# Strided attention beside a gated feed-forward layer: the last eight output groups in PSUM banks of their own, summed over seven pairs beside the last pair's division

### What does this kernel compute?

```python
def _layernorm(x, axis=-1, eps=1e-5):
    m = jnp.mean(x, axis=axis, keepdims=True)
    v = jnp.var(x, axis=axis, keepdims=True)
    return (x - m) / jnp.sqrt(v + eps)

# attention: 16 heads of 64; x is (8, 4096, 1024), one sequence for each core
def _strided_allowed(S):
    i = jnp.arange(S)[:, None]
    j = jnp.arange(S)[None, :]
    return (j % STRIDE == 0) | (jnp.abs(i - j) <= LOCAL)      # STRIDE 4, LOCAL 8
q = (x @ q_w).reshape(B, S, NH, D).transpose(0, 2, 1, 3)
k = (x @ k_w).reshape(B, S, NH, D).transpose(0, 2, 1, 3)
v = (x @ v_w).reshape(B, S, NH, D).transpose(0, 2, 1, 3)
q = q * jax.nn.sigmoid(unity_scale)
scores = jnp.einsum('bhqd,bhkd->bhqk', q, k) / jnp.sqrt(jnp.asarray(D, x.dtype))
scores = jnp.where(allowed, scores, -jnp.inf)
attn = jax.nn.softmax(scores, axis=-1)
out = jnp.einsum('bhqk,bhkd->bhqd', attn, v)
out = out.transpose(0, 2, 1, 3).reshape(B, S, H)
return out @ o_w + o_b

# feed-forward branch
xr = mu_r * x + (1.0 - mu_r) * x_prev
xk = mu_k * x + (1.0 - mu_k) * x_prev
r = jax.nn.sigmoid(jnp.einsum('btc,dc->btd', xr, W_r))
k_act = jnp.square(jax.nn.relu(jnp.einsum('btc,dc->btd', xk, W_k)))
out = r * jnp.einsum('btc,dc->btd', k_act, W_v)

# layer
xn = _layernorm(x, axis=-1)
x = x + attn(xn) + ffn(xn)
```

### What was edited?

Each of the last eight output groups is given a bank: 6, 7, 0, 1, 2 and 3 for the first six, 4 and 5 for the last two. TensorE sums the first six over seven of the eight pairs as soon as those are divided, then waits for the last pair's division and adds that pair to each of the six, and then does the last two groups over all pairs. VectorE reads the groups in the same order as before, from the new banks. The number of matmuls stays the same.

```diff
--- before.py
+++ after.py
@@ -181,6 +181,11 @@
                 return "o", t, n - o_fill(t, 0)
 
     NFILL = 16 * NT
+
+
+
+    def fill_bank(n):
+        return 6 + n % 2 if n < NFILL - 8 else (6, 7, 0, 1, 2, 3, 4, 5)[n - NFILL + 8]
 
     def tile_fills(t):
         first = q_fill(t + 1, 0) if t < NT - 1 else o_fill(t - 1, 0)
@@ -469,13 +474,13 @@
             what, t, j = fill_of(n)
             v.wait_ge(fill_ps, n + 1)
             if what == "q":
-                v.tensor_scalar(qT[t % 2][:, j * 512:(j + 1) * 512], bank(6 + n % 2), qscale, None,
+                v.tensor_scalar(qT[t % 2][:, j * 512:(j + 1) * 512], bank(fill_bank(n)), qscale, None,
                                 ALU.mult).then_inc(fill_evac, 1)
             else:
                 f, half = divmod(j, 2)
                 v.wait_ge(y2_ld[f], 16 * (t + 1))
                 yh = yio[f][:, half * 512:(half + 1) * 512]
-                v.tensor_tensor(yh, bank(6 + n % 2), yh, ALU.add).then_inc(fill_evac, 1)
+                v.tensor_tensor(yh, bank(fill_bank(n)), yh, ALU.add).then_inc(fill_evac, 1)
 
         def take_weighed(p):
             v.wait_ge(av_ps, p + 1)
@@ -781,9 +786,27 @@
                         weigh_band(p)
                 if k >= 1:
                     next(beside, None)
-        for j in range(8):
-            for _ in fill(o_fill(NT - 1, j)):
-                pass
+
+        def last_output(j, pairs):
+
+            f, half = divmod(j, 2)
+            for i in pairs:
+                inst = pe.matmul(bank(fill_bank(NFILL - 8 + j)),
+                                 attnT[(NT - 1) % 2][:, i * 512 + f * 128: i * 512 + (f + 1) * 128],
+                                 wo[:, i * 1024 + half * 512: i * 1024 + (half + 1) * 512],
+                                 start=(i == 0), stop=(i == 7))
+            return inst
+
+        pe.wait_ge(attn_done, 2 * (NPAIR - 1))
+        pe.wait_ge(fill_evac, NFILL - 8)
+        for j in range(6):
+            last_output(j, range(7))
+        pe.wait_ge(attn_done, 2 * NPAIR)
+        for j in range(6):
+            last_output(j, (7,)).then_inc(fill_ps, 1)
+        pe.wait_ge(av_evac, 2 * NPAIR)
+        for j in (6, 7):
+            last_output(j, range(8)).then_inc(fill_ps, 1)
 
     with nc.Block() as block:
         @block.sync
```

### What does the profiler show before the change?

The page is one execution under the profiler, slowest core; times in us unless marked ns, Lnnn a source line. Parts: engine busy times, 40 slices in busy tenths (PEclk is TensorE's granted clock), DMA queues, the critical chain, the costliest instruction groups (busy, mean ns, idle before and its releaser), DMA issues.

```text
span 1399.6 us, 20687 instructions; the slowest of 8 cores (1393.5 to 1399.6 us)
## 1 busy us (share of the span) xinstructions
PE 1302.8 (93%) x6912; PEld 523.5 (37%) x6912; DVE 641.5 (46%) x965; ACT 878.5 (63%) x1168; POOL 127.7 (9%) x112
## 2 busy tenths in 40 slices
PE   2569999999999999996999999999999999999995
PEld 1234444444444444442333333333333333333332
DVE  6522838383838383442334444333344444333432
ACT  1222424242424242421999999999999999999991
POOL 3101111111212021121000000000000000000000
PEclk9889999999999999998999999999999999999998
DMA  8993424242525152653505014140141421402111
GB/s 193 187 172 105 163 87 181 84 184 78 189 73 195 59 209 78 145 184 113 106 1 153 31 56 128 61 152 31 46 138 46 126 73 46 137 31 91 61 46 75
DMA packets 58396, 151.09 MB, mean 108 GB/s; under 512 B 4420, under 2 KB 22852, under 8 KB 56248
## 3 DMA queue, kind: packets, MB, share of 16 engines
q1 hardware_dynamic: 40760, 101.53, 22.8%
q0 software_dynamic: 17536, 48.24, 13.2%
HBM read 106.76 MB, written 57.67 MB: 117 GB/s over the span
## 4 chain that ended last, share of the span: by engine, by line
PE 81%; ACT 7%; DMA 6%; issue 2%; another core or an unknown queue 1%; DVE 1%; POOL 1%; SPq 0%; ACTq 0%; DVEq 0%; POOLq 0%
PE ps L618 37%; PE ps L731 16%; PE ps L723 10%; PE ps L692 7%; PE ps L679 7%; ACT W L598 6%; DMA W<-v_w 3%; PE ps L745 1%; DMA B<-x 1%; PE ps L716 1%; PE ps L609 1%; DMA y_scr<-B 1%; ACT W L595 1%; DMA B<-xnT_scr 0%
## 5 line engine op out<-in xcount | busy, mean ns | idle before, releaser
L598 ACT ACTIVATE W<-ps 128x1024 bf16<-128x1024 f32 x512 | 501.8, 1025 | 15.4 <-PE ps L723 7.4
L618 PE MATMUL ps<-W,B 128*128 128x512 bf16 x1536 | 339.9, 383 | 29.4 <-DMA W<-v_w 14.1
L731 PE MATMUL ps<-W,vs 128*128 128x512 bf16 x1024 | 309.9, 384 | 1.5 <-ACT W L598 1.5
L618 PE MATMUL ps<-B,W 128*128 128x512 bf16 x1024 | 228.0, 381 | 5.4 <-DMA W<-k_w 5.4
L618 PEld LDWEIGHTS ps<-W,B 128*128 128x128 bf16 x1536 | 150.6, 98 | 213.3 <-issue 38.4
L484 DVE COPY W<-ps 128x512 f32<-128x512 f32 x64 | 44.3, 692 | 381.9 <-PE ps L731 381.9
L679 PE MATMUL ps<-B,W 128*128 128x512 bf16 x512 | 151.7, 389 | 9.6 <-DVE B L472 6.3
L692 PE MATMUL ps<-W 128*128 128x512 bf16 x512 | 151.2, 386 | 5.3 <-DVE W L492 5.3
L618 PEld LDWEIGHTS ps<-B,W 128*128 128x128 bf16 x1024 | 100.0, 98 | 124.6 <-issue 8.6
L574 ACT ACTIVATE B<-ps 128x512 f32<-128x512 f32 x64 | 38.2, 597 | 155.1 <-PE ps L618 143.6
L731 PEld LDWEIGHTS ps<-W,vs 128*128 128x128 bf16 x1024 | 63.6, 98 | 114.5 <-issue 93.5
(11 more groups left out here) (65 smaller groups left out, 998.6 us busy)
## 6 DMA issues: line engine op xcount, KB each, us to landing
B<-x SPq DMA_DIRECT2D x64, 512.0 KB, 6.2
y_scr<-B POOLq DMA_DIRECT2D x32, 512.0 KB, 3.4
B<-y_scr SPq DMA_DIRECT2D x32, 512.0 KB, 13.4
out<-B POOLq DMA_DIRECT2D x32, 512.0 KB, 2.9
B<-v_scr SPq DMA_DIRECT2D x30, 324.0 KB
v_scr<-B SPq DMA_DIRECT2D x24, 384.0 KB, 2.3
xnT_scr<-B SPq DMA_DIRECT2D x8, 1024.0 KB, 11.1
B<-xnT_scr SPq DMA_DIRECT2D x8, 1024.0 KB, 4.8
```

The lines of the kernel that those rows point to most:

```text
L598: a.activation(pbuf[g % 4], src, AF.Exp).then_inc(e_done, 1)
L618: inst = pe.matmul(bank(group_bank(n)), weights(i), moving(i), start=(i == 0), stop=(i == 7))
L731: inst = pe.matmul(bank(4 + h), vs[:, g * 1536 + pr * 192 + 64 * h: g * 1536 + pr * 192 + 64 * h + 128], pbuf[g % 4][:, h * 512:(h + 1) * ...
```

### How long did it take before?

| | us |
|---|---|
| time, median of 3 runs | 1398.49 (1397.3 to 1399.1) |
| profiled execution, its own time | 1401.15 |
| its span on the slowest core (core 1) | 1399.6 |
| spans of the eight cores | 1393.5 to 1399.6 |
| PE busy | 1302.8 (93%) |
| ACT busy | 878.5 (63%) |
| DVE busy | 641.5 (46%) |
| mean granted TensorE clock, core 1 | 0.981 |

### Did it help?

Run time went down by 0.53%.

The changed kernel takes 1391.45 us (median of 6 runs) against 1398.8 us for the kernel before (6 runs beside them). The ratio is 0.9947, with a 95% interval of 0.9934 to 0.9961: 7.4 us faster (5.5 to 9.2 us, the interval times 1398.8). One of the six runs of the changed kernel took 1424.65 us in a slower state of the chip, which the kernel before shows in some of its runs too, and the ratio leaves it out.

The account below looks back on a forecast made before the run. The prediction took one chain as the bound: last weighing, division wait, 64 output matmuls, last addition, store and tail. TensorE ending 7.7 us earlier, cut to 7.2 by VectorE's additions, turned 1398.49 into 1391.3 us; range 1389.0 to 1394.6.

Parts of the forecast that it names:

- The hidden division: At the last pair's division: 42 of 64 output matmuls, 0.215 us each, fill the 5.25 us wait and outlast it.
- five steps: The last pair's division, between its weighing and the output matmuls; TensorE waits through it from 1367.67 to 1372.92.
- The clock: In the output matmuls: TensorE, working on without the gap, keeps clock 1.00; 2.4 of 16.18 us came from 0.50.
- The rival of the prediction: In the output matmuls: clock falls to 0.50 anyway and stays, 0.43 us per matmul, 1404.5 us; unlikely, slower given 0.02.
- VectorE's pace: Behind the output matmuls: eight additions of 0.70 us from 1377.0 end at 1382.8; gain 7.2 us, not 7.7.
- The tail: Behind the last addition: stays 9.6 us; stores 1.4 us apart just fit; eight cores storing might cost 2 us more.

### Why was the prediction right?

**Main cause.** The kernel became 7.4 us faster (ratio 0.9947, 0.9934 to 0.9961) because TensorE, which had stood still for 5.25 us while the last pair of heads was divided, now does output matmuls there, and because its clock is no longer lost to that standstill. Between the last weighing of values and the last addition 21.5 to 22.4 us passed on the eight cores before, and 14.7 us after. On the slowest core of before, that is the 5.25 us of the wait plus 2.35 us in the 64 output matmuls, which shrank from 16.18 to 13.83 us. The two parts were told apart: with the separate banks but no matmul ahead of the division, the ratio was 0.9994 (0.9985 to 1.0004), so the banks only make room; with matmuls of no use in the wait of the old kernel the time fell by 0.19% (0.10 to 0.29%), about 2.7 us, and the output matmuls took 13.99 us.

**The hidden division: right.** The prediction put 42 of 64 matmuls, at 0.215 us each, into the wait and had them end after the division. They did: 64 in 13.83 us are 0.216 us each, and the division was done about 4.0 us before the 42 were through. It hid the whole division (what the prediction called five steps are seven instructions in the trace: two copies, three on ScalarE, two products), without making it slower: from the first copy to the last product 4.94 us passed on the slowest core after, and 4.94 us before.

**The clock: right, and worth a third of the gain on the slowest core** (2.35 of 7.6 us). In the old kernel the granted clock fell to 0.50 (1.2 GHz) about 2.9 us after TensorE's last matmul (the windows below, of core 1; the granted clock is the third number from the end), and stayed there for the first eleven or so output matmuls, at 0.43 us each.

```profile
1370.00:1370.50 0.50, 0.00 (x0) 0.00 (x0) 0.00 (x0) 0.49 (x1) 0.00 (x0) 1.00 0.00 0
1370.50:1371.00 0.50, 0.00 (x0) 0.00 (x0) 0.00 (x0) 0.36 (x1) 0.00 (x0) 0.57 0.00 0
```

The prediction forecast 1.00 (2.4 GHz) throughout and the trace shows 1.00. The Trainium skill says, in "TensorE: Matmul & The Clock Gate", section "What's actually happening", that the throttled state is the default and that activity releases it; the run with the thrown-away matmuls agrees, since work that produced nothing kept the clock at 1.00. The rival of the prediction, a clock of 0.50 in spite of the work and 1404.5 us, did not come up. Its price of 0.43 us for a matmul was right, though the window of the old kernel from which it was read has eight matmuls in 3.00 us, which by division would be 0.375 us each: the window counts matmuls that lie only partly in it, and the weight loads in the timeline stand 0.43 us apart.

**VectorE's pace: mis-sized, by 0.4 us.** The prediction had eight additions of 0.70 us one behind another, ending after TensorE, and took 0.5 us off the gain for it. In the trace seven of them took 4.28 us, one every 0.60 us, although each lasts 0.69: neighbouring additions overlap. The eighth waited 0.26 us for TensorE. So TensorE sets the end, and the stage is 14.7 us and not 15.1. The old kernel had shown this pace: its copies of the last pair's two banks began at 1367.83 and 1368.43, 0.60 us apart at 0.69 us each, while the two products behind the division, the second on other partitions than the first, began 0.71 apart:

```profile
1367.83 0.69 DVE L484 COPY W<-ps 128x512 f32<-128x512 f32 x1 [4.89 <-PE ps L731]
1368.43 0.68 DVE L485 COPY W<-ps 128x512 f32<-128x512 f32 x1
...
1371.37 0.68 DVE L491 TENSOR_TENSOR W<-W 64x512 bf16<-64x512 f32 x1 [2.25 <-ACT W L585]
1372.08 0.69 DVE L492 TENSOR_TENSOR W<-W 64x512 bf16<-64x512 f32 x1
```

The Trainium skill, "VectorE: DVE Perf Modes", section "Two Vector instructions with no wait between them", has this as a model: an instruction is held until the earlier ones have finished when its inputs or its output start in another group of 32 partitions than the last ones in the same memory did; the section "The DRAIN you can't avoid" of that page adds that one that is not held starts earlier. The trace agrees with it in both cases: the additions all start at partition 0 and overlap, the second product starts at partition 64 and doesn't.

**The tail: mis-sized, by 0.5 us the other way.** The prediction kept the 9.6 us from the last addition to the end and allowed up to 2 us for stores that meet. It is 10.1 to 10.2 us on all cores. The four stores are now issued within 4.1 us instead of 10.5. In their order they took 3.0, 3.2, 3.5 and 3.4 us to land on the slowest core (the last 3.3 to 3.4 us on all cores) instead of 2.9 to 3.0 each. The prediction had them 1.4 us apart and 1.3 us of data each, so that they just fit; but the faster additions issued the first three 1.2 us apart, and 0.52 MB at the 377 GB/s measured there are 1.4 us (an estimate), so one would run into the next. With four groups ahead instead of six the last stores stood 3.6 us apart, and the tail was 9.7 us again. In that kernel only the second store, 1.2 us behind the first, was late (3.1 to 3.2 us on every core), and the last landed in 2.9 to 3.0. That crowding of stores is the cause is thus borne out by a changed spacing, on all eight cores. That the delay goes with a store's place in its own core's row speaks for the core's own transfers; the other seven cores' stores were not taken away in any run, so their part was not separated.

The two misses nearly cancel, which is why 1391.3 us was so near the 1391.45 measured: that closeness is luck, and the sum was better than its terms. A gain of 6.8 to 7.7 us in the stage, less 0.5 us in the tail, is 6.3 to 7.2 us; the measured 7.4 us lies a little above that, with an interval (5.5 to 9.2) that holds it. Which core ends last changes from run to run, and nothing finer was settled.

### What carries over to other kernels?

Where an accumulation waits for its last term, start it with the terms that are there, as many as fill the wait: here 28 matmuls (6.0 us) did for a wait of 5.25 us what 42 did, and six groups ahead only crowded the stores at the end. Price a standstill of TensorE at more than its length: 5.25 us of waiting cost 1.5 to 2.4 us more in the matmuls behind it, and half-filling it (3.0 us of work, 2.2 us open) kept the clock on only four of eight cores. Read the start-to-start distance of neighbouring instructions, not their length, when a queue of them is to be priced.

### What did the runs show of the hardware?

- A standstill of 2.2 us was enough for the granted clock to fall to 0.50 on four of eight cores of the same run, and on core 0 it fell when matmuls had been running again for about 1.1 us. In the old kernel it fell about 2.9 us into the standstill on core 1. A clock that falls behind a resumed burst had not been expected.
- The loss has a spread of its own: in the old kernel the 64 output matmuls took 15.4 to 16.3 us over the cores for the same work, against 13.8 us at full clock.
- Additions of 128 x 512 float32 from PSUM last 0.69 us but follow each other every 0.60 us when nothing holds them.
- One core's DMA engines were 92 to 96% busy at 367 to 377 GB/s with four stores of 512 KB issued 1.2 to 1.7 us apart; over the cores they landed in 2.9 to 3.6 us, the last in 3.3 to 3.4, where stores 3.45 us or more apart took 2.9 to 3.0.
